# A decoder layer on eight cores: first projections in plain fp32, weight halves later, one expert low part behind the shares

### What is the reference?

```python
# x, ctx: (4, 256, 256) fp32
x = x + attention(layernorm(x))   # 16 query heads, 4 key heads, D=128, RoPE, window of 128 and its block before
x = x + fp8_dequant(layernorm(x)) @ fp8_dequant(ctx) + bias      # amax over the whole tensor
x = x + experts(layernorm(x))     # softmax router, top 4 of 32 experts
# attention: q = xn @ q_kernel; k = xn @ k_kernel; v = xn @ v_kernel; rope; softmax; @ out_kernel
# expert e:  (silu(xn @ gate_w[e].T) * (xn @ up_w[e].T)) @ down_w[e].T, weighted by its share
```

### What does the change do?

Four things change. The first step's key and queries and the first batch's values are computed from the raw fp32 weights and an fp32 copy of the transposed rows, two matmuls in place of six; the rows' halves are made from that copy afterwards, in one piece. Halving of pieces moves: `wq0` and `wv` are halved later (high parts before the values and in turn 1, low parts on GpSimd in turns 1 and 2), and the low parts of `wo0` to `wo3` in turns 3 to 6. VectorE does the cosine product of the second step's first query ahead of the addition that ends the second key's rotation. GpSimd's low part of chunk 3's gate moves from turn 16 to behind the shares. Loads are put in the new order, and the counts of dummy products (`WARM`, `BRIDGE`) change.

```diff
-WARM_START, WARM_NORMED, WARM_KEY = 3, 1, 0
-BRIDGE_KEY, BRIDGE_QUERY, BRIDGE_TURN, BRIDGE_PROBS, BRIDGE_ROWS, BRIDGE_SCORES = 1, 2, 4, 2, 2, 0
+WARM_START, WARM_NORMED = 8, 1
+BRIDGE_KEY, BRIDGE_QUERY, BRIDGE_TURN, BRIDGE_PROBS, BRIDGE_ROWS, BRIDGE_SCORES = 3, 4, 4, 3, 3, 3
...
 # SyncE, loads
-                for name in split_order[4:7]:
-                    load_piece(name)
+                load_piece("wq2")
+                load_piece("wq3")
                 sp.dma_start(ctx_raw[:], ctx_in).then_inc(ctx_loaded, 16)
-                for b in range(2, B):
-                    load_x(b)
-                for name in split_order[7:]:
-                    load_piece(name)
...
+                for name in OUTS:
+                    load_piece(name)
+                for b in range(2, B):
+                    load_x(b)
...
 # TensorE
+                def plain_proj(kind, t, bank):
+                    name = {"K": "wk", "V": "wv", "Q": "wq0"}[kind]
+                    w = w_raw(name).rearrange("p (a n) -> p a n", a=CC)
+                    pe.wait_ge(plain_ready, TPB)
+                    pe.wait_ge(piece_loaded[piece_no[name]], 16)
+                    if kind == "V":
+                        for cc in range(CC):
+                            last = nc.tensor.matmul(bank, xnt_plain[:, cc, t * P:(t + 1) * P], w[:, cc, :],
+                                                    start=cc == 0, stop=cc == CC - 1)
+                    else:
+                        for j in range(1 if kind == "K" else 2):
+                            ds = slice((2 * t + j) * D, (2 * t + j + 1) * D)
+                            for cc in range(CC):
+                                last = nc.tensor.matmul(bank[:, j * T:(j + 1) * T], w[:, cc, ds], xnt_plain[:, cc, :],
+                                                        start=cc == 0, stop=cc == CC - 1)
+                    last.then_inc(proj_full, 1)
...
+                    if kind in "KQV" and which == 0:
+                        plain_proj(kind, t, bank)
+                        return
...
+                pe.wait_ge(piece_high[piece_no["wk"]], 1)
                 bridge(BRIDGE_KEY)
                 key(1)
...
 # ScalarE
-                split_piece("wq0")
+                act.wait_ge(plain_ready, TPB)
+                nc.scalar.activation(xnt_hi[:], xnt_plain[:], ACT.Copy).then_inc(first_high, 1)
                 key(0)
                 split_piece("wq1")
                 query(0, 0)
                 query(0, 1)
                 key(1)
-                split_piece("wv")
...
                 split_piece("wq2")
                 exps(0, 0)
-                split_piece("wo0")
+                split_piece("wq0")
...
+                    if turn == 2:
+                        split_piece("wo0")
+                    if turn == 1:
+                        split_piece("wv")
...
 # VectorE
+                dve.wait_ge(first_high, 1)
+                lower(xnt_lo[:], xnt_plain[:], xnt_hi[:]).then_inc(first_low, 1)
+                dve.wait_ge(proj_full, unit_no[("K", 0, 0)] + 1)
                 lower_piece("wk")
-                normed(0, 0)
-                normed(0, 1)
-                lower_piece("wq0")
                 key(0)
+                query(0, 0)
                 rotate_key(0)
+                query(0, 1)
                 lower_piece("wq1")
-                query(0, 0)
-                query(0, 1)
                 key(1)
                 rotate_query(0, 0)
-                lower_piece("wv")
                 rotate_query(0, 1)
                 key_low(0)
+                query(1, 0)
                 rotate_key(1)
-                query(1, 0)
...
 # GpSimd
-                lower_piece("wo0")
...
-                    if 3 <= turn <= 5:
-                        lower_piece(f"wo{turn - 2}")
+                    if turn == 1:
+                        lower_piece("wq0")
+                    if turn == 2:
+                        lower_piece("wv")
+                    if 3 <= turn <= 6:
+                        lower_piece(f"wo{turn - 3}")
...
                         low_parts(2, GATE, UP, DOWN)
-                        low_parts(3, GATE)
...
                 pool.wait_ge(shares_ready, 1)
-                low_parts(3, UP, DOWN)
+                low_parts(3, GATE, UP, DOWN)
```

More of the change, by code:

```diff
@@ L45 @@
 ROUND_TO_4_BITS = 1.5 * 2.0 ** 20
-DVE_PIECES = 5
 CTX_AFTER = 9
 OWN_AFTER = 14
-WARM_START, WARM_NORMED, WARM_KEY = 3, 1, 0
-BRIDGE_KEY, BRIDGE_QUERY, BRIDGE_TURN, BRIDGE_PROBS, BRIDGE_ROWS, BRIDGE_SCORES = 1, 2, 4, 2, 2, 0
+WARM_START, WARM_NORMED = 8, 1
+BRIDGE_KEY, BRIDGE_QUERY, BRIDGE_TURN, BRIDGE_PROBS, BRIDGE_ROWS, BRIDGE_SCORES = 3, 4, 4, 3, 3, 3
 WARM_ROWS, WARM_SCALED, WARM_ROUND, WARM_ROUTER = 12, 6, 1, 1
@@ L107, in bass_decoder_layer @@
     unit_no = {u: n for n, u in enumerate(projection_units())}
-    act_no = {u: n for n, u in enumerate([u for u in projection_units() if u[0] not in "AO"])}
+    act_no = {u: n for n, u in enumerate([u for u in projection_units() if u[0] not in "AO" and u[:2] != ("X", 0)])}
     PROJ = ["wk", "wq0", "wv", "wq1", "wq2", "wq3"]
@@ L113, in bass_decoder_layer @@
     piece_no = {name: n for n, name in enumerate(PIECES)}
-    split_order = ["wk", "wq0", "wq1", "wv", "wq2", "wo0", "wq3", "wo1", "wo2", "wo3"]
-    split_no = {name: n for n, name in enumerate(split_order)}
     GATE, UP, DOWN = 0, 1, 2
@@ L182, in bass_decoder_layer @@
         ctx = ExitStack()
-        sb(ctx, "up_to_ctx", [P, 2, 1024], F32)
         ctx_raw = sb(ctx, "ctx_raw", [P, B, CC * C], F32)
         ctx_tmp = sb(ctx, "ctx_tmp", [P, CC * C], F32)
+        xnt_plain = sb(ctx, "xnt_plain", [P, CC, T], F32)
         ctx.close()
@@ L319, in bass_decoder_layer @@
         xn_ready = sem("xn_ready")
-        weight_hi = sem("weight_hi")
-        weight_lo = sem("weight_lo")
+        plain_ready = sem("plain_ready")
+        first_high = sem("first_high")
+        first_low = sem("first_low")
+        piece_high = [sem(f"piece_high{n}") for n in range(len(PIECES))]
+        piece_low = [sem(f"piece_low{n}") for n in range(len(PIECES))]
         proj_full = sem("proj_full")
@@ L416, in w_flat, with freed @@
             return (proj_hi, proj_lo)[part][:, PROJ.index(name), :]
+        def freed(u):
+            return u + 1 - TPB
         def w_raw(name):
@@ L520, in proj @@
                     bank = proj_ps[:, u % 2, :]
-                    wait(pe, proj_free, u - 1)
+                    wait(pe, proj_free, freed(u - 2))
+                    if kind in "KQV" and which == 0:
+                        plain_proj(kind, t, bank)
+                        return
                     if kind == "X":
@@ L533, in proj @@
                     name = {"K": "wk", "V": "wv"}.get(kind, f"wq{which % HK}")
-                    pe.wait_ge(proj_free, unit_no[("X", b, TPB - 1)] + 1)
-                    pe.wait_ge(weight_lo, split_no[name] + 1)
+                    if b == 0:
+                        pe.wait_ge(first_low, 1)
+                    else:
+                        pe.wait_ge(proj_free, freed(unit_no[("X", b, TPB - 1)]))
+                    pe.wait_ge(piece_low[piece_no[name]], 1)
                     wh, wl = w_piece(name, 0), w_piece(name, 1)
@@ L588, in values @@
                     pe.wait_ge(pt_lo_done, 3 * s + (1 if blk == 0 else 3))
-                    pe.wait_ge(proj_free, unit_no[("V", b, TPB - 1)] + 1)
+                    pe.wait_ge(proj_free, freed(unit_no[("V", b, TPB - 1)]))
                     wait(pe, o_lo_done, 2 * s + (blk if s <= OWN_BANK_FROM else blk - 1))
                     if (s, blk) == (OWN_BANK_FROM, 1):
-                        pe.wait_ge(proj_free, len(unit_no))
+                        pe.wait_ge(proj_free, freed(len(unit_no) - 1))
                     ds = slice(g * D, (g + 1) * D)
@@ L604, in project_out @@
                     b, g = s // HK, s % HK
-                    pe.wait_ge(weight_lo, split_no[f"wo{g}"] + 1)
+                    pe.wait_ge(piece_low[piece_no[f"wo{g}"]], 1)
                     if g == 0:
@@ L627, in key @@
                         proj(("K", s, 0))
-                    if s == 0:
-                        warm_up(WARM_KEY)
                 def query(s, t):
@@ L857, in split_piece @@
                 def split_piece(name):
-                    act.wait_ge(piece_loaded[piece_no[name]], 16)
-                    nc.scalar.activation(w_flat(name, 0), w_raw(name),
-                                         ACT.Copy).then_inc(weight_hi, 1)
+                    n = piece_no[name]
+                    act.wait_ge(piece_loaded[n], 16)
+                    nc.scalar.activation(w_flat(name, 0), w_raw(name), ACT.Copy).then_inc(piece_high[n], 1)
                 def proj(unit):
@@ L867, in proj @@
                     act.wait_ge(proj_full, u + 1)
-                    if kind == "X":
+                    if kind == "X" and which == 0:
+                        nc.scalar.activation(xnt_plain[:, :, t * P:(t + 1) * P],
```

(19 more changed lines are left out.)

### What did one profiled run look like?

How to read it: one execution, slowest core, us unless ns; L and a number is a source line. 1 busy time by engine, 2 the same in 40 slices (tenths; PEclk the granted TensorE clock), 3 DMA queues, 4 the chain that set the end, 5 groups by cost and what they waited for, 6 DMA issues and landing times.

```text
span 277.3 us, 5719 instructions; the slowest of 8 cores (273.9 to 277.3 us)
## 1 busy us (share of the span) xinstructions
PE 259.4 (94%) x1841; PEld 238.5 (86%) x1841; DVE 236.6 (85%) x654; ACT 218.9 (79%) x567; POOL 195.0 (70%) x167
## 2 busy tenths in 40 slices
PE   6597789899999999999999999999999999889996
PEld 2386578798999999999999998999999999589995
DVE  2649979999998889889999898979998777767984
ACT  1568689999989999697889897989888989346621
POOL 0128669956599969849687578668576869719980
PEclk9669999999999999999999999999999999999999
DMA  6999300000000000000000002700039200491000
GB/s 146 286 283 316 130 1 0 2 0 4 1 4 0 0 2 1 2 1 0 2 1 2 0 4 89 254 1 2 0 118 315 82 2 0 137 331 45 1 2 20
DMA packets 4637, 17.96 MB, mean 65 GB/s; under 512 B 768, under 2 KB 1664, under 8 KB 3456
## 3 DMA queue, kind: packets, MB, share of 16 engines
q1 hardware_dynamic: 4608, 17.60, 20.1%
HBM read 17.47 MB, written 0.13 MB: 63 GB/s over the span
## 4 chain that ended last, share of the span: by engine, by line
PE 60%; ACT 13%; DVE 10%; POOL 6%; issue 6%; DMA 3%; SPq 0%; ACTq 0%; DVEq 0%; POOLq 0%
PE proj_ps L513 17%; PE acc_ps L513 10%; PE o_ps L513 7%; PE pt_ps L579 5%; PE score_ps L513 5%; ACT probs L942 4%; PE score_ps L566 3%; DMA proj_raw<-wq_in 3%; PE up_ps L513 3%; POOL low_middle L447 3%; PE gate_ps L513 3%; ACT swap L880 2%; DVE q_rot L1181 2%; PE acc L814 2%; ACT swap L881 1%
## 5 line engine op out<-in xcount | busy, mean ns | idle before, releaser
L942 ACT ACTIVATE probs<-probs,row_max 128x128 f32<-128x128 f32 (+1 forms) x128 | 57.2, 450 | 5.9 <-DVE row_max L1200 5.2
L1645 POOL TENSOR_TENSOR probs<-probs,row_inv 128x512 f32<-128x512 f32 (+1 forms) x32 | 49.4, 1544 | 7.7 <-DVE row_inv L1223 7.7
L513 PE MATMUL proj_ps<-xnt_hi,proj_hi 128*128 128x256 f32 x160 | 48.3, 302 | 4.3 <-DVE proj_lo L1138 1.3
L1618 POOL TENSOR_TENSOR swap<-swap,sin_sb 128x512 f32<-128x512 f32 x32 | 44.9, 1404 | 9.5 <-ACT swap L881 9.5
L513 PE MATMUL proj_ps<-xnt_lo,proj_hi 128*128 128x256 f32 x160 | 46.5, 290 | 0.0
L513 PE MATMUL proj_ps<-xnt_hi,proj_lo 128*128 128x256 f32 x160 | 46.5, 290 | 0.0
L1181 DVE TENSOR_TENSOR q_rot<-q_rot,swap 128x512 f32<-128x512 f32 x32 | 37.9, 1184 | 0.5 <-POOL swap L1618 0.4
L513 PEld LDWEIGHTS proj_ps<-xnt_hi,proj_hi 128*128 128x128 f32 x160 | 31.9, 199 | 7.0 <-DVE v_lo L1138 1.7
L513 PE MATMUL acc_ps<-out_hi,o_hi 128*128 128x256 f32 x120 | 33.9, 282 | 0.0
L513 PE MATMUL acc_ps<-out_lo,o_hi 128*128 128x256 f32 x120 | 33.6, 280 | 0.0
L513 PE MATMUL acc_ps<-out_hi,o_lo 128*128 128x256 f32 x120 | 33.5, 279 | 0.0
(11 more groups left out here) (284 smaller groups left out, 821.9 us busy)
## 6 DMA issues: line engine op xcount, KB each, us to landing
raw_middle<-expert_in SPq DMA_DIRECT2D x3, 1152.0 KB, 11.5
raw_end<-expert_in SPq DMA_DIRECT2D x3, 1152.0 KB, 11.5
raw_early<-expert_in SPq DMA_DIRECT2D x2, 1152.0 KB, 9.0
proj_raw<-wq_in SPq DMA_DIRECT2D x4, 512.0 KB, 9.9
out_raw<-wo_in SPq DMA_DIRECT2D x4, 512.0 KB, 18.0
x_res<-x_in SPq DMA_DIRECT2D x4, 256.0 KB, 12.3
ctx_raw<-ctx_in SPq DMA_DIRECT2D x1, 1024.0 KB, 15.2
proj_raw<-wk_in SPq DMA_DIRECT2D x1, 512.0 KB, 6.0
```

The costliest lines, as they stand in the source:

```text
L513: last = nc.tensor.matmul(dst, a, b_, start=start and n == 0, stop=stop and n == 2, skip_group_check=skip)
L942: last = nc.scalar.activation(p, p, ACT.Exp, bias=row_max[:, s % 2, h, blk:blk + 1], scale=-1.0, accum_out=row_sum[:, s % 2, h, blk:blk + 1])
L1618: nc.gpsimd.tensor_tensor(v, v, sin_sb[:].unsqueeze(1).to_broadcast([P, 2, T]), ALU.mult).then_inc(rope_sin, 1)
L1645: nc.gpsimd.tensor_tensor(p, p, inv, ALU.mult).then_inc(prob_norm, 1)
```

### What were the times without the change?

| | us |
|---|---|
| median of 3 runs (lowest, highest) | 279.85 (278.51, 280.52) |
| the profiled execution's own time | 279.38 |
| its span, slowest core (all cores) | 277.3 (273.9 to 277.3) |
| TensorE busy | 259.4 (94%) |
| VectorE busy | 236.6 (85%) |
| ScalarE busy | 218.9 (79%) |
| GpSimd busy | 195.0 (70%) |
| mean granted clock of TensorE, by die | 0.985 and 0.985 |

### Did it help?

Run time went up by 11.3%.

The changed kernel is slower: 1.1129 times the time of before, 95% interval 1.1072 to 1.1185. The profiled execution took 311.58 us against 279.38 us, its span 309.7 us against 277.3 us.

What follows compares the result with a forecast made beforehand. TensorE was taken as the limit from about 55 us to the router. The 279.85 us before, less 1.3 us kept ahead and net nothing behind, gave about 278.5 us, range 275.8 to 281.0 us.

Steps and rivals of the forecast that it cites:

- the first one: From about 55 us to the router: TensorE is the limit, so the change acts only ahead of and behind that stretch.
- a 2 us gain: Ahead of the TensorE-bound stretch: first key's low part, and the scores behind it, about 2 us earlier.
- The way to end slower that was named: Turns 1 and 2: two added low parts, some 2.4 us each, delay probabilities; with tail waits about 282 us; over 1% slower 0.09.
- The start: Ahead of about 55 us: first queries start some 2.3 us earlier, first key's low part about 2 us earlier.
- the giving back in turns 1 and 2: ScalarE and GpSimd, nearly or wholly full, take two halvings and two low parts; most of 2 us goes back.
- the forecast 1.3 us: Ahead of the TensorE-bound stretch: the gain kept of about 2 us after turns 1 and 2.
- The tail: Behind the TensorE-bound stretch: moving one low part gives about 1.6 us, some 1.6 us returns as waits; net nothing.

### Why was the prediction wrong?

The forecast was 278.5 us, from 275.8 to 281.0 us, and a 9% chance of slower; the kernel came out 11% slower.

**Main cause: the output projection's weights come too late.** A weight piece has a rounded high half and a low part, the rest; TensorE's products need both. The change makes the low parts of the four output pieces in turns 3 to 6 of GpSimd's loop; until then the first was made ahead of turn 0 and the others one turn earlier. GpSimd makes the low part of a turn behind that turn's first probabilities, and by then TensorE already stands before the output projection that needs it. TensorE waits 18.2 us in four places. The four groups of 24 products behind these waits run at a granted clock of 1.2 GHz for most of their length (means of 0.64, 0.51, 0.50 and 0.63 of 2.4 GHz) and take 4.55 + 5.49 + 5.49 + 4.63 = 20.16 us in place of 4 x 2.83 = 11.32 us, 8.8 us more. Together that is 27.0 us. With these parts alone put a turn back the span fell from 309.7 to 283.5 us, and the kernel before with nothing changed but the later halving of these pieces rose from 277.3 to 302.7 us.

**The same fault once more, smaller.** The value weights' low part, moved to turn 2, is waited for 4.6 us, and the six, three and six products behind it take 2.90, 1.28 and 2.08 us, where later groups of the same size take 1.40, 0.70 and 1.40 us. With that part put a turn back as well as the four, the kernel stood at 1.0047 times before.

**The step that failed** was the first one: from about 55 us to the router TensorE is the limit, so the change can act only ahead of that stretch and behind it. That held for the kernel before, where TensorE is busy for 109.69 of the 110 us from 55 to 165 us. But the change itself put operands of TensorE late in that stretch, and nearly the whole loss lies between 60 and 147 us. The forecast treated the moved pieces as load: it asked what two added low parts do to engines that are already full, and let most of a 2 us gain go back for it. It had no term for the four output pieces and never asked when TensorE wants each moved piece. The rows for it were in the trace of before: the first output projection starts at 74.38 us, the low part of that turn ends at 78.96 us, so a piece moved to that place is 4.6 us late, and four such pieces some 18 us. The way to end slower that was named, probabilities held back by GpSimd for about 282 us, is not what happened: TensorE waits 0.6 us in all for probabilities in the changed kernel, and 3.2 us, 2.8 us of it at one place, when two low parts stand in turn 1.

**The clock was left out.** The forecast had no term for it. Behind each wait of 4.1 to 5.2 us the products ran at half speed; nine dummy products in each of the four waits for output pieces, with the weights as late as ever, added to the changed kernel, took that kernel from 1.1129 to 1.0914 times before. The Trainium skill, "TensorE: Matmul & The Clock Gate", Part 1, says of the gate that "the default state is throttled, and activity releases the throttle". The trace agrees: behind the wait of 5.21 us that ends at 122.95 us the granted clock is 0.50 until 128.44 us, and with TensorE at work it is 1.00 from 128.90 us on.

**The start came as forecast, and the gain grew beyond it.** "About 2 us earlier" was said of the first key's low part. On a core whose first rows landed alike (statistics from 5.23 and 5.26 us) it began at 23.88 us before and 21.77 us after, 2.1 us earlier. The first probabilities were scaled 3.5 us earlier (39.98 to 36.47 us), those of the next two turns 3.0 and 2.0 us. So the giving back in turns 1 and 2 is there too, and 2.0 us, more than the forecast 1.3 us, was left until TensorE met the first late piece. What made 3.5 us of the 2.1 us was not taken apart; the forecast counted the work that comes to GpSimd in turns 1 and 2, and not the low part of the first output piece that leaves it ahead of turn 0 (2.40 us at 30.51 us).

**The tail came as forecast.** Forecast: 1.6 us gained ahead of the shares, 1.6 us lost behind them, when one low part moves behind them. From the last addition of rows to GpSimd's first part behind the shares it was 13.4 us before (236.80 to 250.18) and 12.0 us after (268.92 to 280.90), a gain of 1.4 us; from there to the result 24.5 us before (to 274.66) and 26.2 us after (to 307.08), a loss of 1.7 us.

The sum on the cores shown: 277.3 + 27.0 for the output pieces + 7.3 for the value weights (4.6 us of waiting and 2.7 us of slow products) - 1.4 of the earlier start left in turn 2 (61.73 to 60.34 us; the first rows of the core shown after landed 1.95 us later than those of the core shown before) + 0.3 in the tail = 310.5 us; the span is 309.7 us, and the 0.8 us between them stay open.

### What carries over to other kernels?

When work on an off-path engine is moved later, look up two times in the trace for each moved piece: when the place it is moved to ends, and when its reader starts. Programs that run in turns hide this, since the engines are not in the same turn at the same time: here GpSimd does its work of one turn while TensorE is in the next. An engine that is never idle before a change can still be made to wait by it. And price a wait of TensorE above its length: 18.2 us of waiting brought 8.8 us of half-speed products with it.

### What did the runs show of the hardware?

A tensor operation on two 8-column tiles on VectorE took 1.23 us before. The timeline of before:

```profile
238.31 1.23 DVE L1503 TENSOR_TENSOR above_mean<-row_most,mean_var_two 128x8 f32<-128x8 f32 x1
```

and of after, where it starts between two operations of GpSimd (one ends at 270.40 us, the next starts at 270.49 us):

```profile
270.43 0.17 DVE L1539 TENSOR_TENSOR above_mean<-row_most,mean_var_two 128x8 f32<-128x8 f32 x1
```

Before, it ends at 239.54 us, as GpSimd's low part that began at 237.66 us ends (239.51 us). The Trainium skill, "SBUF — State Buffer", section "Who interferes with whom", states that a VectorE instruction with two inputs in SBUF contends with a GpSimd instruction that reads SBUF, and that the one that comes second blocks until the other is done; these two rows agree. The longer operation is not what the tail gains by: before, VectorE's work on the maxima is done at 239.82 us even so, and VectorE then stands 0.82 us more until GpSimd, behind the same low part, has made `rstd_two`. The 1.4 us gained ahead of the shares come from that GpSimd operation, which starts 2.98 us behind the last addition of rows before (at 239.78 us) and 1.57 us behind it after (at 270.49 us).
